# Attention scores from each head's own 32 rows, and small steps in another order

## The diff under test

The scores are computed head by head: the 32 rows of a head's queries are the stationary operand and the 32 rows of its keys, straight from `k_stage`, the moving one. Four heads of one chunk go to four PSUM banks, 64 columns each, so a tile takes 72 matmuls in place of 18. The buffer `kB`, its clearing and the 256 spreading DMAs are gone. All tiles use banks 2 to 5, so a tile's scores wait for VectorE's read of the tile before. VectorE reads the new layout. Besides, second FFN parts are placed differently (the list FILL; its sum stays 24), the statistics of the next group's input move to later places on VectorE, GpSimd makes the mask ahead of the norms and clears `space_g` ahead of the bias additions, and ScalarE makes one pooled copy first, which releases the others.

```diff
-        kB = sb("kB", [P, 2, 2 * KC, HQ, P], F16)
...
+        S_BANK = 2
...
-        FILL = [4, 1, 1, 2, 2, 1, 1, 3, 1, 2, 2, 2, 1, 0, 0, 0, 1, 0]
+        FILL = [4, 2, 1, 3, 2, 1, 0, 1, 1, 2, 3, 2, 1, 0, 0, 0, 1, 0]
...
@@ SyncE
-            def spread_k(t):
-                for i in range(HQ):
-                    q = slice(HD * i, HD * i + HD)
-                    sp.dma_start(kB[q, t % 2, :, i, :],
-                                 k_stage[q, :, :, t * P:(t + 1) * P].rearrange("p h c n -> p (h c) n"))\
-                      .then_inc(s[f"kB_in{t % 2}"], 16)
...
@@ GpSimd
             def prepare(g):
-                for t in range(TILES):
-                    norm(norm1, t, g, s["stats1"], s["norm1"])
-
                 pl.wait_ge(s["adj_in_"], count(g, 16, 16))
                 rest(0)
                 pl.tensor_scalar(mask[:, :, :], adj_in[:, :, :], 0.0, MASKED, ALU.is_le, ALU.mult)\
                   .then_inc(s["mask0_set"], 1)
+                for t in range(TILES):
+                    norm(norm1, t, g, s["stats1"], s["norm1"])
...
-                pl.memset(kB[:, :, :, :, :], 0.0).then_inc(s["setup_pool"], 1)
...
+                pl.wait_ge(s["z_set"], count(g, 1, 1))
+                rest(1)
+                pl.memset(space_g[0:SROWS, :, :], 0.0).then_inc(s["p2z_clear"], 1)
                 for t in range(TILES):
                     pl.wait_ge(s["hid_ready"], count(g, TILES, t + 1))
                     pl.tensor_tensor(x1[:, t, :], x1[:, t, :], bf2_bc[:, :], ALU.add).then_inc(s["x1b_set"], 1)
-                pl.wait_ge(s["bc_ps"], count(g, 1, 1))
-                rest(1)
-                pl.memset(space_g[0:SROWS, :, :], 0.0).then_inc(s["p2z_clear"], 1)
...
@@ ScalarE
                 act.wait_ge(s["gp_ps"], count(g, 1, 1))
+                act.copy(pooled(pool[0], 0), gp_pooled).then_inc(s["pool_hi"], 1)
                 act.copy(gathered(gat[0]), gp_gathered).then_inc(s["gat_hi"], 1)
-                for i in range(3):
-                    last = act.copy(pooled(pool[0], i), gp_pooled)
+                act.wait_ge(s["pool_hi"], count(g, 2, 1))
+                for i in range(1, 3):
+                    last = act.copy(pooled(pool[0], i), pooled(pool[0], 0))
...
@@ VectorE
                 def shift(t):
                     pr = probs[t]
-                    sp_ = psum[:, 2 + 2 * (t % 2):4 + 2 * (t % 2), :].rearrange("p b n -> p (b n)")
-                    sc = sp_[:, 0:HEADS * NODES].rearrange("p (h n) -> p h n", n=NODES)
+                    sc = psum[:, S_BANK:S_BANK + HQ, 0:KC * NODES].rearrange("p i (c n) -> p c i n", n=NODES)
+                    by_bank = pr.rearrange("p (c i) n -> p c i n", i=HQ)
+                    allowed = mask[:, t, :].unsqueeze(1).unsqueeze(1).to_broadcast([P, KC, HQ, NODES])
                     dve.wait_ge(s["s_ps"], count(g, TILES, t + 1))
-                    dve.tensor_tensor(pr, sc, mask[:, t, :].unsqueeze(1).to_broadcast([P, HEADS, NODES]),
-                                      ALU.add).then_inc(s["s_read"], 1)
+                    dve.tensor_tensor(by_bank, sc, allowed, ALU.add).then_inc(s["s_read"], 1)
...
                 weighted(2)
+                sum_of(0)
                 turned(3)
...
-                sum_of(0)
...
-                if more:
-                    y_stats(g + 1, 0)
-                    y_stats(g + 1, 1)
                 dve.wait_ge(s["bc_ps"], count(g, 1, 1))
...
-                if more:
-                    y_stats(g + 1, 2)
-                    y_stats(g + 1, 3)
                 dve.wait_ge(s["gat_hi"], count(g, 1, 1))
...
                 dve.tensor_tensor(p2, s2, ...).then_inc(s["p2_shift"], 1)
+                if more:
+                    y_stats(g + 1, 0)
...
                 last.then_inc(s["p2_set"], 1)
+                if more:
+                    y_stats(g + 1, 1)
+                    y_stats(g + 1, 2)
...
                 last.then_inc(s["p2T_lo"], 1)
+                if more:
+                    y_stats(g + 1, 3)
...
@@ TensorE, scores(t)
-                    if t >= 2:
-                        pe.wait_ge(s["s_read"], count(g, TILES, t - 1))
-                    pe.wait_ge(s[f"kB_in{t % 2}"], count(g, 128, 64 * (t // 2 + 1)))
+                    if t >= 1:
+                        pe.wait_ge(s["s_read"], count(g, TILES, t))
                     for c in range(KC):
                         for n, (a, k) in enumerate(((0, 0), (0, 1), (1, 0))):
-                            for b in range(2):
-                                own = slice(b * NODES, (b + 1) * NODES)
-                                tok = slice(t * P + b * NODES, t * P + (b + 1) * NODES)
-                                o = psum[b * NODES:(b + 1) * NODES, 2 + 2 * (t % 2) + c // 2,
-                                         (c % 2) * 256:(c % 2) * 256 + 256]
-                                last = pe.matmul(o, qT[a][:, c, tok], kB[:, t % 2, k * KC + c, :, own],
-                                                 start=(n == 0), stop=(n == 2))
+                            for i in range(HQ):
+                                for b in range(2):
+                                    head = slice(HD * i, HD * i + HD)
+                                    tok = slice(t * P + b * NODES, t * P + (b + 1) * NODES)
+                                    o = psum[b * NODES:(b + 1) * NODES, S_BANK + i, c * NODES:(c + 1) * NODES]
+                                    last = pe.matmul(o, qT[a][head, c, tok], k_stage[head, k, c, tok],
+                                                     start=(n == 0), stop=(n == 2))
                     last.then_inc(s["s_ps"], 1)
```

More of the change, by code:

```diff
@@ L254, in gnn_ffn_kernel @@
         FILL1 = [2, 2, 2, 2, 4]
-        FILL = [4, 1, 1, 2, 2, 1, 1, 3, 1, 2, 2, 2, 1, 0, 0, 0, 1, 0]
+        FILL = [4, 2, 1, 3, 2, 1, 0, 1, 1, 2, 3, 2, 1, 0, 0, 0, 1, 0]
         PARAMS_IN = 16 * 17
-        POOL_SETUP = 7
+        POOL_SETUP = 6
         ROWS_IN = 16 * 5
@@ L263, in gnn_ffn_kernel @@
             f1_bias_set rows_in bm_rows same_set ident_set
-            x_in adj_in_ stats1 norm1 y_ready t1_ps yT_hi yT_lo k_ps k_hi k_lo kB_in0 kB_in1 v_ps v_hi v_lo vB_in0 vB_in1
+            x_in adj_in_ stats1 norm1 y_ready t1_ps yT_hi yT_lo k_ps k_hi k_lo v_ps v_hi v_lo vB_in0 vB_in1
             q_ps q_hi q_lo mask0_set ones_set xbv_set qB_clear p2z_clear adj_used s_ps s_read p_shift p_exp
@@ L453, in both @@
             def both(g, feed, more):
-                sp.wait_ge(s["k_lo"], count(g, KC, KC))
-                spread_k(0)
-                spread_k(1)
                 first = isinstance(g, int) and g == 0
[L458 to L462, removed]
+                if first:
+                    load_w(FFN_1)
+                    load_w(FFN_1 + 1)
                 for t in range(2, TILES):
@@ L505, in _ @@
             pl.memset(minus_half[:, :], -0.5).then_inc(s["setup_pool"], 1)
-            pl.wait_ge(s["setup_pool"], POOL_SETUP - 2)
+            pl.wait_ge(s["setup_pool"], POOL_SETUP - 1)
             def norm(buffers, t, g, ready, signal):
@@ L1121, in both @@
                 also(1)
-                if more:
-                    y_stats(g + 1, 2)
-                    y_stats(g + 1, 3)
                 dve.wait_ge(s["gat_hi"], count(g, 1, 1))
-                dve.wait_ge(s["pool_hi"], count(g, 1, 1))
                 dve.tensor_tensor(gathered(gat[1]), gp_gathered, gathered(gat[0]), ALU.subtract).then_inc(s["gat_lo"], 1)
+                dve.wait_ge(s["pool_hi"], count(g, 2, 2))
                 for i in range(3):
```

## What the kernel has to compute

```python
# graph attention: H = 12 heads of HD = 32; x is (128, 64, 384), adj is (128, 64, 64)
q = _split_heads(input_graph @ Wq + bq)
k = _split_heads(input_graph @ Wk + bk)
v = _split_heads(input_graph @ Wv + bv)
scores = jnp.einsum('bhqd,bhkd->bhqk', q, k) / sqrt(HD)
scores = scores + beta * adj_e
scores = jnp.where(adj_e > 0, scores, -9e15)
probs = softmax(scores, axis=-1)
out = jnp.einsum('bhqk,bhkd->bhqd', probs, v)
...
# later, per token: 384 -> 1536 -> 384
n2 = _ln(h, g2, b2)
ffn = gelu(n2 @ W1 + bf1) @ W2 + bf2
return h + ffn
```

## The kernel as it stood

| what | value |
|---|---|
| median of 3 executions | 1892.63 us (1892.57 to 1893.94) |
| profiled execution, its time | 1891.48 us |
| its span | 1889.4 us |
| PE (TensorE matmul) busy | 1814.5 us, 96% |
| PEld (weight load) busy | 1095.9 us, 58% |
| DVE (VectorE) busy | 1148.1 us, 61% |
| ACT (ScalarE) busy | 919.8 us, 49% |
| POOL (GpSimd) busy | 731.9 us, 39% |
| PE matmul instructions | 14801 |
| mean granted TensorE clock | 0.984 of full speed |
| chain that ended last | PE 69%, DVE 17%, issue 5%, POOL 4%, ACT 2%, DMA 2% |
| kB<-space_k DMAs | 256 issues of 48.0 KB, 2.2 us to landing |

### Its profile

One profiled execution on the slowest core, in us unless ns is written; L12 is line 12 of the kernel. 1 busy time (PEld: TensorE's weight loads), 2 busy tenths in 40 slices (PEclk: granted clock), 3 DMA queues, 4 the chain that ended last, 5 costly groups with the idle time before them and its releaser, 6 DMA issues.

```text
span 1889.4 us, 39524 instructions
## 1 busy us (share of the span) xinstructions
PE 1814.5 (96%) x14801; PEld 1095.9 (58%) x14801; DVE 1148.1 (61%) x3191; ACT 919.8 (49%) x1665; POOL 731.9 (39%) x992
## 2 busy tenths in 40 slices
PE   6789999999999999999999999999999999999989
PEld 3465655656566565655656565565656656565554
DVE  6765765747566574765747566574766647476550
ACT  3536455454554545455454545545355454545532
POOL 4324435334342433435343343433344343443512
PEclk9879999999999999999999999999999999999989
DMA  5311111011111101111011111101111110111000
GB/s 170 86 39 26 38 36 33 23 27 33 32 38 27 38 14 32 38 36 33 24 26 33 32 38 32 37 15 30 35 36 35 28 22 31 32 38 34 15 14 17
DMA packets 124013, 66.12 MB, mean 35 GB/s; under 512 B 100666, under 2 KB 123796, under 8 KB 123796
## 3 DMA queue, kind: packets, MB, share of 16 engines
q1 hardware_dynamic: 123796, 63.20, 13.8%
HBM read 25.01 MB, written 12.58 MB: 20 GB/s over the span
## 4 chain that ended last, share of the span: by engine, by line
PE 69%; DVE 17%; issue 5%; POOL 4%; ACT 2%; DMA 2%; SPq 1%; POOLq 0%; DVEq 0%; ACTq 0%
PE psum L1276 42%; PE psum L1342 10%; PE psum L1569 4%; PE psum L1442 4%; POOL x L577 3%; PE psum L1284 2%; DVE bn L914 2%; DVE space_g L1083 2%; PE psum L1558 2%; POOL rstd L513 1%; PE psum L1611 1%; DMA vB<-space_v 1%; DVE space_q_lo L1034 1%; PE psum L1467 1%; PE psum L1602 1%
## 5 line engine op out<-in xcount | busy, mean ns | idle before, releaser
L521 POOL TENSOR_TENSOR hT_lo<-space_g,hT_hi 128x512 f16<-128x512 f32 x192 | 222.3, 1158 | 386.6 <-ACT hT_hi L659 386.6
L1276 PE MATMUL psum<-space_n,w_hi 128*128 128x512 f16 x1152 | 345.1, 381 | 1.9 <-DVE space_n L935 1.6
L1342 PE MATMUL psum<-w_hi,hT_lo 128*128 128x384 f16 x768 | 251.3, 327 | 0.0
L1342 PE MATMUL psum<-w_hi,hT_hi 128*128 128x384 f16 x768 | 251.2, 327 | 0.0
L1342 PE MATMUL psum<-w_lo,hT_hi 128*128 128x384 f16 x768 | 251.2, 327 | 0.0
L513 POOL TENSOR_TENSOR rstd<-ve,minus_half 128x1 f32<-128x1 f32 (+1 forms) x192 | 116.1, 605 | 311.0 <-DVE neg_mean L923 308.9
L658 ACT ACTIVATE space_g<-psum,vecs 128x512 f32<-128x512 f32 x192 | 132.0, 688 | 196.3 <-PE psum L1276 196.1
L1276 PE MATMUL psum<-space_n,w_lo 128*128 128x512 f16 x576 | 219.2, 381 | 0.0
L1276 PEld LDWEIGHTS psum<-space_n,w_hi 128*128 128x128 f16 x1152 | 107.6, 98 | 138.0 <-issue 17.3
L1008 DVE TENSOR_TENSOR space_u<-psum,space_u 128x768 f16<-128x768 f32 x64 | 60.8, 950 | 158.1 <-ACT space_u L719 158.1
L998 DVE TENSOR_TENSOR space_p<-psum,mask 128x768 f32<-128x768 f32 x64 | 61.3, 958 | 151.0 <-PE psum L1442 151.0
(11 more groups left out here) (247 smaller groups left out, 4173.3 us busy)
## 6 DMA issues: line engine op xcount, KB each, us to landing
vB<-space_v SPq DMA_DIRECT2D x256, 49.5 KB, 2.0
xin<-x_dram SPq DMA_DIRECT2D x16, 768.0 KB, 4.7
kB<-space_k SPq DMA_DIRECT2D x256, 48.0 KB, 2.2
out_dram<-resid SPq DMA_DIRECT2D x64, 192.0 KB, 1.9
hT_hi<-L_ffn_W_dram SPq DMA_DIRECT2D x4, 576.0 KB, 4.2
adj_in<-adj_dram SPq DMA_DIRECT2D x16, 128.0 KB, 4.5
hT_lo<-L_ffn_W_dram SPq DMA_DIRECT2D x3, 576.0 KB, 4.0
hT_hi<-L_gnn_Wv_dram SPq DMA_DIRECT2D x1, 576.0 KB, 5.9
```

Source lines behind the costliest of these rows:

```text
L521: pl.tensor_tensor(hT[1][:, m, :], gel[m % 2][:, :], hT[0][:, m, :], ALU.subtract)\
L1276: last = pe.matmul(o, lhs(k, a), rhs(k, b), start=(n == 0), stop=(n == total_ - 1))
L1342: last = pe.matmul(bank(6 + t % 2, width=D), hT[a][:, m, t * P:(t + 1) * P], w_2[b][:, m, :], start=(n == 0), stop=(n == 3 * HC - 1))
```

## A guess before measuring

TensorE, busy 96% of the span, was taken as the bound. Gains of 22 us (scores), 3.7 us (spread-key waits) and 1 us (moved steps), discounted to 20 us, gave 1892.6 - 20 = 1872 us, range 1846 to 1914.

## Measured

Faster: a run takes 2.4% less time than it did.

The changed kernel took 1846.83 us (median of 4 executions, 1844.54 to 1849.39) against 1892.6 us before. The ratio is 0.976 (95% interval 0.975 to 0.978): 46 us less, where 1872 us had been forecast.

The account below looks back on a forecast made before the run.

Parts of the forecast that it names:

- The pace of the scores: TensorE's scores: eight array places side by side give 0.39 us a tile, starts and form hold 0.75; saves 22 us.
- waits for the spread keys: TensorE's waits for the spread-key DMAs: they go with the DMAs, a gain of 3.7 us.
- this discount of 6.7 us: On the whole summed gain: cut to 20 us because the overlap on the array was unproven.
- The counter-case: TensorE's scores: row strips add no concurrency, 72 matmuls keep 21.7 ns, 1.56 us a tile, about 1918 us; slower 0.28.
- the moved statistics and fills only exchange small waits: TensorE's waits at its VectorE partners: a few us each over the whole run; the moves gain 1 us net.
- Hidden costs: Single set of score banks: VectorE's 0.96 us read of a tile is hidden behind 3.99 us of feed matmuls.

## Review

### Why the direction was right and the size was not

The time fell by 46 us, from 1892.6 to 1846.8; 20 us had been forecast, 1872 us, with 1846 to 1914 us as the range. The time lies just within the range, and the gain is more than twice the forecast.

**Main cause.** The largest part of the 46 us comes from the scores, the next from the new order of fills and small steps (16.5 us, below), and some 4 us from an earlier start (the first scores begin at 40.0 us in place of 43.8 us). The scores of a tile went from 1.10 us on TensorE to 0.70 us, 25.6 us over 64 tiles, because their 72 matmuls run side by side on four strips of 32 rows and two column halves. With the same 72 matmuls all put on one strip a tile took 1.25 us and the kernel 1892.7 us; with all 72 over the full 128 rows it took 1.26 us and the kernel 1889.7 us. So fewer rows by themselves bring nothing, and without the strips the change would have lost its gain. In those two kernels the same rows also wrote to four PSUM banks, where in the changed kernel each strip has its own; that part was not tried apart.

**The pace of the scores: right.** It was reasoned that the places of the array would work at the same time, which alone would give 0.39 us a tile, and that starts and the change of array form would hold it near 0.75 us. It took 0.70 us, and so 25.6 us were saved where 22 had been reckoned. The 0.36 us added for starts and form stood on no row; that it came out so near is in part luck. The terms of the sum, 22 us for the scores, 3.7 us for waits for the spread keys and 1 us for the moved steps, made 26.7 us and were cut to 20 because the overlap was unproven; the overlap was there, so this discount of 6.7 us was wrong too. The Trainium skill says in "TensorEngine Tiling (Array Packing)", section "Key Properties", that different tiles of the array can load weights and multiply in parallel, and the trace agrees: 9.7 ns a matmul over eight places against 17.4 ns over two. The same page of the Trainium skill warns in "Instruction Overhead" not to gain tiles from a dimension that is already small, with some 60 cycles for each matmul. Here 64 columns on eight places still beat 256 columns on two (0.70 against 1.10 us a tile).

**The counter-case: wrong pace.** It took the 21.7 ns of the weighing products, probabilities times values (36 in 0.78 us), for a pace of 72 and came to 1.56 us a tile and about 1918 us, which is outside the stated range besides. Even with strips unused the measured tile was 1.25 us. The starts in the traces show why: the pairs of weighing products begin about 32 ns apart, and so do the pairs of the 72 on one strip. That is 16 ns a matmul; the rest of the 0.78 us is the first start and the end of the last product, which 72 in a row have once and not twice.

**The step that failed: "the moved statistics and fills only exchange small waits", 1 us net.** The forecast gave the new order of fills and small steps a gain of 1 us for the whole run. They save 1.1 us in every group where the clock stays at full, 16.5 us over 15 groups. A kernel with the new order alone showed the same shorter stages while its keys were still spread by DMA. The trace of the kernel before held the rows to see this in: of TensorE's waits, one of 8.0 us came in all 16 groups (0.36 us a time after the first) and one of 7.7 us in 12 of them (0.64 us a time). A small wait that comes back in every group, with a stage next to it from which a 0.98 us part of feed can be moved, is worth its total. After the change the first is left in one group only, and the second is gone; a wait of 0.3 us for `Z` is new in 15. Which of the moved steps freed which wait was not tried one by one.

**Not in the forecast at all: the clock.** The order alone brought only 4.5 us and the scores alone 21 us, 20 us less together than the 46 us of both. The cause is TensorE's granted clock. In the stretch behind the 24 small float32 products of a group with `Z`, the weights of the pooling, it fell to half in 12 of groups 1 to 15 for the order alone, at 1.5 us or more each, 21 us in all; with the scores alone it fell in 6, for 8.4 us; in the changed kernel it fell in 3, for 4.4 us, about as much as in the kernel before (4, for 4.2 us). The shorter stages were there in the order alone and in the full change alike. That the full change meets so few of these falls was not reasoned for, and so it is luck that its gain shows whole; what makes one group fall and the next one not stays open.

**Hidden costs: right.** VectorE's read of a tile's scores (0.96 us) stays behind the 3.99 us of feed although there is one set of banks. Removing the 256 DMAs of spread keys was worth little: with them and their waits put back the kernel took 1850.4 us, 3.5 us more, not clear of noise, and a group's period stayed at 109.6 us.

### What to carry to other kernels

When heads of 32 rows are multiplied, address each head's own rows and spread them over all row strips and column halves, each strip into a bank of its own as here (another split of banks was not tried); with keys padded to full height three of the four strips only multiply zeros. That the padding also needed a DMA mattered little here. In a kernel whose bottleneck is fed in small parts, count how often each short wait comes: a third to two thirds of a microsecond in every group is a total worth moving a part of feed for. When two halves of a change do not add up, look at the granted clock stage by stage before looking for an interaction of the work.

### What the runs showed that was not expected

- Six matmuls in a row on one strip are nearly as fast as neighbours on different strips (0.76 against 0.70 us for 72), while all 72 on one strip take 1.25 us. So strips must overlap across a run of six.
- 32 rows or 128 rows make no difference for 64-column matmuls on two halves: 1.25 and 1.26 us for 72.
- The granted clock falls to half behind 24 small float32 products, in 3 to 12 of 15 like groups. With all scores on one strip it fell in every second group, with the order alone in nearly every one, so its rate changes with the rest of the group, in a way that was not worked out. The fall costs the stretch about 1.5 us, so two kernels with stages of equal length can differ by 17 us.
